# Broadcast rows by DMA, new step orders and an earlier flag load in a sparse graph-attention layer

## The edit

The six vectors are no longer loaded as one row of 1 x 1536 and spread over the partitions by three matmuls against a row of ones and three copies on ScalarE; one DMA on the queue of SyncE writes them to all partitions, behind the last half of the adjacency and ahead of w1 and w2. The waits on `tail_ready` become waits on `tail_in`, or go. All four lists of steps are made anew. SyncE reads the flag ahead of the last store, no longer behind the landing of all stores; TensorE's step `flags` and VectorE's `flags2` are now the last of their lists.

```diff
 TENSOR_STEPS = steps("""
-    qk_over:0 tail_over:0 prefix:0 own_kv:0 list:0 own_q:0 turn:0.0 own_kv:1 own_q:1 own_kv:2 turn:0.1 prefix:1
-    own_q:2 own_kv:3 turn:1.0 spread_T:0 list:1 own_q:3 qx:0 near_k:0.0 turn:0.2 rest_kv:0 spread_T:1 near_k:0.1
-    turn:1.1 near_v:0.0 turn:1.2 near_v:0.1 back:0 near_k:1.0 mxe:0 rest_kv:1 qx:1 ctx:0 prefix:2 near_v:1.0
-    near_v:1.1 near_k:1.1 turn:2.0 list:2 ctxT:0 turn:3.0 near_k:2.0 turn:2.1 back:1 wo:0 near_k:2.1 turn:2.2 mxe:1
...
-    wo:2 mxe:3 ff1:1.0 ff1:1.1 near_v:3.1 h1T:2 ctx:3 ff2:1 ctxT:3 ff1:2.0 wo:3 ff1:2.1 h1T:3 flags:0 ff2:2 ff1:3.0
-    ff1:3.1 ff2:3
+    qk_over:0 prefix:0 own_kv:0 list:0 own_q:0 own_kv:1 own_q:1 own_kv:2 turn:0.0 turn:0.1 prefix:1 own_q:2 own_kv:3
+    turn:1.0 spread_T:0 own_q:3 turn:0.2 rest_kv:0 list:1 spread_T:1 near_k:0.0 qx:0 turn:1.1 near_v:0.0 near_k:0.1
+    near_v:0.1 back:0 near_k:1.0 near_k:1.1 turn:1.2 mxe:0 rest_kv:1 qx:1 prefix:2 turn:2.1 near_v:1.0 list:2 turn:2.0
+    ctx:0 near_k:2.0 near_k:2.1 ctxT:0 spread_T:2 near_v:1.1 back:1 turn:3.0 turn:2.2 wo:0 mxe:1 rest_kv:2 qx:2
...
+    ff1:1.1 near_v:3.1 ctx:3 h1T:2 ff2:1 ctxT:3 ff1:2.0 wo:3 ff1:2.1 h1T:3 ff2:2 ff1:3.0 ff1:3.1 ff2:3 flags:0
 """)
 VECTOR_STEPS = steps("""
...
-    less:3 less_rest:3 nh:2 weigh_rest:3 weigh_near:3 ctxn:3 norm2:1 flags:0 norm1:3 nh:3 flags2:0 norm2:2 norm2:3
-    norm2b:3
+    norm1:2 less_rest:3 less:3 weigh_rest:3 norm2:0 nh:2 weigh_near:3 ctxn:3 norm2:1 norm1:3 nh:3 norm2:2 flags:0
+    norm2:3 norm2b:3 flags2:0
 """)
 GPSIMD_STEPS = steps("""
-    near:0.0 near:0.1 near:1.0 q_add:0 rest:0 own:0 near:1.1 q_add:1 q_bk:0 q_bk:1 near:2.1 rest:1 bias_x:0
-    rest_prod:0 near:3.0 near:2.0 weigh_own:0 add_rows:0 rest_prod:1 q_add:2 q_add:3 q_bk:2 own:1 rest:2 near:3.1
...
+    near:0.0 near:0.1 near:1.0 rest:0 q_add:0 q_bk:0 near:1.1 q_add:1 own:0 q_bk:1 rest_prod:0 rest:1 near:2.1 q_add:2
+    bias_b2:0 near:2.0 bias_x:0 weigh_own:0 near:3.0 q_bk:2 rest_prod:1 add_rows:0 rest:2 own:1 q_add:3 weigh_own:1
...
 """)
 LOADS = steps("""
-    adj:0.0 adj:0.1 wqkv:0 xT:0 adj:1.0 adj:1.1 adj:2.0 adj:2.1 wo:0 x_own:0 adj:3.0 adj:3.1 w1:0 w2:0
+    adj:0.0 adj:0.1 wqkv:0 xT:0 adj:1.0 adj:1.1 adj:2.0 adj:2.1 wo:0 x_own:0 adj:3.0 adj:3.1 tail:0 w1:0 w2:0
 """)
...
+            def load_tail(_):
+                sp.dma_start(tail_b[:, :], tail_rows.partition_broadcast(P)).then_inc(tail_in, 16)
...
-            for v in range(T):
+            for v in range(T - 1):
                 store(v)
+            sp.wait_ge(flag_ready, 1)
+            nf = sp.value_load(flag[0:1, 0:1], min_val=0, max_val=1)
+            store(T - 1)
             for i in range(2):
                 sp.wait_ge(out_stored[i], 16 * T // 2)
-            sp.wait_ge(flag_ready, 1)
-            nf = sp.value_load(flag[0:1, 0:1], min_val=0, max_val=1)
...
             def bias_b2(_):
 
-                pool.wait_ge(tail_ready, 3)
+                pool.wait_ge(tail_in, 16)
...
-            act.dma_start(rows[0:1, 2 * D:8 * D], tail_rows.unsqueeze(0)).then_inc(tail_in, 16)
...
-            def tail_out(_):
-                for i in range(3):
-                    act.wait_ge(rows_done, 2 + i)
-                    nc.scalar.copy(tail_b[:, 2 * i * D:2 * (i + 1) * D], tail_banks[i]).then_inc(tail_ready, 1)
...
-            def tail_over(_):
-                pe.wait_ge(tail_in, 16)
-                for i in range(3):
-                    nc.tensor.matmul(tail_banks[i], ones_r[0:1, :], rows[0:1, 2 * (i + 1) * D:2 * (i + 2) * D], start=True, stop=True).then_inc(rows_done, 1)
```

More of the change, by code:

```diff
@@ L27 @@
 TENSOR_STEPS = steps("""
-    qk_over:0 tail_over:0 prefix:0 own_kv:0 list:0 own_q:0 turn:0.0 own_kv:1 own_q:1 own_kv:2 turn:0.1 prefix:1
-    own_q:2 own_kv:3 turn:1.0 spread_T:0 list:1 own_q:3 qx:0 near_k:0.0 turn:0.2 rest_kv:0 spread_T:1 near_k:0.1
-    turn:1.1 near_v:0.0 turn:1.2 near_v:0.1 back:0 near_k:1.0 mxe:0 rest_kv:1 qx:1 ctx:0 prefix:2 near_v:1.0
-    near_v:1.1 near_k:1.1 turn:2.0 list:2 ctxT:0 turn:3.0 near_k:2.0 turn:2.1 back:1 wo:0 near_k:2.1 turn:2.2 mxe:1
-    spread_T:2 rest_kv:2 prefix:3 qx:2 near_v:2.0 list:3 turn:3.1 near_v:2.1 qx:3 ctx:1 h1T:0 spread_T:3 near_k:3.0
@@ L33 @@
-    ff1:0.0 back:2 ctxT:1 near_k:3.1 turn:3.2 mxe:2 wo:1 ff1:0.1 rest_kv:3 ctx:2 ff2:0 ctxT:2 h1T:1 near_v:3.0 back:3
-    wo:2 mxe:3 ff1:1.0 ff1:1.1 near_v:3.1 h1T:2 ctx:3 ff2:1 ctxT:3 ff1:2.0 wo:3 ff1:2.1 h1T:3 flags:0 ff2:2 ff1:3.0
-    ff1:3.1 ff2:3
+    qk_over:0 prefix:0 own_kv:0 list:0 own_q:0 own_kv:1 own_q:1 own_kv:2 turn:0.0 turn:0.1 prefix:1 own_q:2 own_kv:3
+    turn:1.0 spread_T:0 own_q:3 turn:0.2 rest_kv:0 list:1 spread_T:1 near_k:0.0 qx:0 turn:1.1 near_v:0.0 near_k:0.1
+    near_v:0.1 back:0 near_k:1.0 near_k:1.1 turn:1.2 mxe:0 rest_kv:1 qx:1 prefix:2 turn:2.1 near_v:1.0 list:2 turn:2.0
@@ L36 @@
+    ctx:0 near_k:2.0 near_k:2.1 ctxT:0 spread_T:2 near_v:1.1 back:1 turn:3.0 turn:2.2 wo:0 mxe:1 rest_kv:2 qx:2
+    near_v:2.0 near_v:2.1 turn:3.1 near_k:3.0 prefix:3 ctx:1 h1T:0 near_k:3.1 qx:3 list:3 ctxT:1 ff1:0.0 back:2
+    ff1:0.1 mxe:2 turn:3.2 wo:1 rest_kv:3 ctx:2 ff2:0 spread_T:3 ctxT:2 near_v:3.0 h1T:1 back:3 wo:2 mxe:3 ff1:1.0
+    ff1:1.1 near_v:3.1 ctx:3 h1T:2 ff2:1 ctxT:3 ff1:2.0 wo:3 ff1:2.1 h1T:3 ff2:2 ff1:3.0 ff1:3.1 ff2:3 flags:0
 """)
 SCALAR_STEPS = steps("""
-    tail:0 qk:0 own:0 turn:0.0 square:0.0 own:1 turn:0.1 own:2 turn:1.0 own:3 spread_T:0 qx:0 turn:0.2 rest_kv:0
@@ L39 @@
[L39 to L43, removed]
+    qk:0 own:0 turn:0.0 own:1 turn:0.1 own:2 turn:1.0 spread_T:0 turn:0.2 own:3 square:1.1 rest_kv:0 spread_T:1 qx:0
@@ new lines @@
+    turn:1.1 square:1.0 turn:1.2 exp_near:0 rest_kv:1 qx:1 exp_rest:0 turn:2.1 turn:2.0 square:2.0 ctxT:0 spread_T:2
+    turn:3.0 turn:2.2 exp_near:1 square:3.1 rest_kv:2 exp_rest:1 qx:2 root1:0 turn:3.1 square:0.0 h1T:0 qx:3 ctxT:1
+    ff1:0.0 exp_near:2 ff1:0.1 turn:3.2 exp_rest:2 root1:1 rest_kv:3 square:0.1 square:2.1 spread_T:3 ctxT:2 h1T:1
+    exp_rest:3 exp_near:3 ff1:1.0 root1:2 ff1:1.1 root2:0 square:3.0 h1T:2 ctxT:3 ff1:2.0 root1:3 ff1:2.1 h1T:3
+    root2:1 ff1:3.0 ff1:3.1 root2:2 root2:3
@@ L44 @@
 """)
 VECTOR_STEPS = steps("""
[L46 to L49, removed]
@@ L50 @@
-    bk_score:3 weigh_rest:1 nh:0 near_prod:2 index:3 rest_score:2 place:2 ctxn:1 near_score:2 max:2 less:2 less_rest:2
-    near_prod:3 weigh_near:2 norm1:1 weigh_rest:2 near_score:3 nh:1 rest_score:3 place:3 ctxn:2 norm2:0 max:3 norm1:2
-    less:3 less_rest:3 nh:2 weigh_rest:3 weigh_near:3 ctxn:3 norm2:1 flags:0 norm1:3 nh:3 flags2:0 norm2:2 norm2:3
-    norm2b:3
+    find:0.0 find:0.1 near_key:0 rest_keys:0 pairs:0 find:1.0 index:0 find:1.1 near_key:1 rest_keys:1 find:2.0
+    bk_score:0 pairs:1 find:2.1 near_key:2 rest_keys:2 index:1 find:3.0 rest_score:0 place:0 near_prod:0 bk_score:1
@@ new lines @@
+    near_score:0 max:0 less:0 find:3.1 less_rest:0 weigh_near:0 pairs:2 weigh_rest:0 near_prod:1 index:2 ctxn:0
+    rest_score:1 place:1 near_score:1 max:1 less:1 near_key:3 bk_score:2 weigh_near:1 less_rest:1 near_prod:2 norm1:0
+    rest_keys:3 bk_score:3 weigh_rest:1 nh:0 pairs:3 ctxn:1 rest_score:2 index:3 place:2 near_score:2 max:2 less:2
+    less_rest:2 weigh_near:2 norm1:1 weigh_rest:2 near_prod:3 nh:1 near_score:3 ctxn:2 rest_score:3 place:3 max:3
+    norm1:2 less_rest:3 less:3 weigh_rest:3 norm2:0 nh:2 weigh_near:3 ctxn:3 norm2:1 norm1:3 nh:3 norm2:2 flags:0
@@ L54 @@
+    norm2:3 norm2b:3 flags2:0
 """)
 GPSIMD_STEPS = steps("""
-    near:0.0 near:0.1 near:1.0 q_add:0 rest:0 own:0 near:1.1 q_add:1 q_bk:0 q_bk:1 near:2.1 rest:1 bias_x:0
-    rest_prod:0 near:3.0 near:2.0 weigh_own:0 add_rows:0 rest_prod:1 q_add:2 q_add:3 q_bk:2 own:1 rest:2 near:3.1
-    q_bk:3 bias_x:1 weigh_own:1 own:2 add_rows:1 rest_prod:2 rest:3 own:3 bias_b2:0 weigh_own:2 bias_x:2 add_rows:2
-    bias_x:3 rest_prod:3 residual:0 weigh_own:3 residual:1 add_rows:3 residual:2 residual:3 affine:0 affine:1 affine:2
+    near:0.0 near:0.1 near:1.0 rest:0 q_add:0 q_bk:0 near:1.1 q_add:1 own:0 q_bk:1 rest_prod:0 rest:1 near:2.1 q_add:2
@@ L60 @@
+    bias_b2:0 near:2.0 bias_x:0 weigh_own:0 near:3.0 q_bk:2 rest_prod:1 add_rows:0 rest:2 own:1 q_add:3 weigh_own:1
+    near:3.1 rest_prod:2 q_bk:3 own:2 add_rows:1 rest:3 own:3 residual:0 bias_x:1 weigh_own:2 add_rows:2 bias_x:2
+    rest_prod:3 weigh_own:3 add_rows:3 residual:1 bias_x:3 residual:2 residual:3 affine:0 affine:1 affine:2
 """)
 LOADS = steps("""
-    adj:0.0 adj:0.1 wqkv:0 xT:0 adj:1.0 adj:1.1 adj:2.0 adj:2.1 wo:0 x_own:0 adj:3.0 adj:3.1 w1:0 w2:0
+    adj:0.0 adj:0.1 wqkv:0 xT:0 adj:1.0 adj:1.1 adj:2.0 adj:2.1 wo:0 x_own:0 adj:3.0 adj:3.1 tail:0 w1:0 w2:0
@@ L94, in build @@
         w2 = sb("w2", [P, KF, D])
-        rows = sb("rows", [1, 8 * D])
+        rows = sb("rows", [1, 2 * D])
         qk_b = sb("qk_b", [P, 2 * D])
@@ L226, in build @@
         qk_bank = bank[7]
-        tail_banks = [bank[2], bank[3], bank[6]]
```

(15 more changed lines are left out.)

## What the kernel has to compute

```python
mask = adj.astype(jnp.float32) + jnp.eye(n, dtype=jnp.float32)      # 4096 x 4096, about 2 ones a row
q = (h @ Wq.T + bq).reshape(n, 8, 32)                               # k and v alike
scores = jnp.einsum('nhd,mhd->hnm', q, k) / jnp.sqrt(jnp.float32(32))
scores = jnp.where(mask[None, :, :] == 0, jnp.float32(-1000000000.0), scores)
attn = jax.nn.softmax(scores, axis=-1)
ctx = jnp.einsum('hnm,mhd->nhd', attn, v).reshape(n, 256)
h1 = _layer_norm(h + ctx @ Wo.T + bo, ln1_g, ln1_b)
ff = jax.nn.relu(h1 @ W1.T + b1) @ W2.T + b2                        # hidden size 1024
h2 = _layer_norm(h1 + ff, ln2_g, ln2_b)
```

## The kernel as it stood

| | us |
|---|---|
| median of 3 runs (lowest, highest) | 117.92 (117.32, 118.32) |
| the profiled execution | 118.64 |
| its span on the slowest core, core 1 | 116.8 |
| spans of the 8 cores | 112.6 to 116.8 |
| TensorE busy | 87.7 (75%) |
| VectorE, ScalarE, GpSimd busy | 69.8, 52.4, 47.6 |
| share of the chain that ended last: DMA, TensorE | 40%, 34% |
| a store of output rows, from issue to landing | 1.7 |

### Profiler output for the unedited kernel

The page is one execution under the profiler, slowest core; times in us unless marked ns, Lnnn a source line. Parts: engine busy times, 40 slices in busy tenths (PEclk is TensorE's granted clock), DMA queues, the critical chain, the costliest instruction groups (busy, mean ns, idle before and its releaser), DMA issues.

```text
span 116.8 us, 1554 instructions; the slowest of 8 cores (112.6 to 116.8 us)
## 1 busy us (share of the span) xinstructions
PE 87.7 (75%) x412; PEld 63.3 (54%) x412; DVE 69.8 (60%) x217; ACT 52.4 (45%) x135; POOL 47.6 (41%) x69
## 2 busy tenths in 40 slices
PE   0619709997847866892858998999999998999400
PEld 0113105662525445480734776968898896899200
DVE  2034583686998179993788998786762554040420
ACT  3102410085314134940563545875868967437200
POOL 4001202056821725676209927757045703910400
PEclk9999999999999999999999999999999999999975
DMA  3999999999999721993011002000000000010020
GB/s 46 295 245 251 330 334 344 321 324 298 321 262 238 226 77 36 314 344 122 0 45 51 0 3 45 0 6 0 0 0 0 0 6 0 20 70 0 6 98 8
DMA packets 3713, 14.85 MB, mean 127 GB/s; under 512 B 626, under 2 KB 1650, under 8 KB 2420
## 3 DMA queue, kind: packets, MB, share of 16 engines
q1 hardware_dynamic: 2976, 13.11, 35.8%
q0 software_dynamic: 576, 1.57, 5.6%
q10 hardware_dynamic: 148, 0.02, 0.2%
HBM read 14.17 MB, written 0.52 MB: 126 GB/s over the span
## 4 chain that ended last, share of the span: by engine, by line
DMA 40%; PE 34%; DVE 8%; SPq 5%; issue 4%; ACT 2%; POOL 1%; DVEq 0%; POOLq 0%
DMA adjb<-in_adj 29%; PE ps L1081 12%; PE ps L1068 11%; DMA work<-in_x,raw 8%; PE ps L1014 3%; DMA work<-in_x,idx 3%; SPq L306 3%; PE ps L1051 2%; DVE raw L654 2%; PE ps L1007 1%; PE ps L986 1%; DVE st L791 1%; SPq L312 1%; PE ps L997 1%; POOL work L386 1%
## 5 line engine op out<-in xcount | busy, mean ns | idle before, releaser
L654 DVE FIND_INDEX8 raw<-ones,adjb 128x8 uint32<-128x2056 int32 x8 | 18.4, 2294 | 0.0
L500 ACT ACTIVATE work<-adjb 128x2048 uint8<-128x2048 int32 x8 | 15.3, 1916 | 0.1
L1068 PE MATMUL ps<-h1T,w 128*128 128x128 f32 x128 | 15.3, 276 | 0.0
L1068 PEld LDWEIGHTS ps<-h1T,w 128*128 128x128 f32 x128 | 15.1, 192 | 0.2
L386 POOL DMA_INDIRECT work<-in_x,raw x4 | 4.2, 1052 | 18.2 <-DVE raw L654 17.9
L528 ACT COPY work<-ps 128x256 f32<-128x256 f32 x12 | 4.5, 376 | 15.4 <-PE ps L986 15.3
L986 PE MATMUL ps<-ident,work 128*128 128x128 f32 x24 | 5.0, 290 | 8.1 <-DMA work<-in_x,raw 4.0
L943 PE MATMUL ps<-wqkv,xTs 128*128 128x512 f32 x16 | 9.4, 718 | 0.0
L986 PEld LDWEIGHTS ps<-ident,work 128*128 128x128 f32 x24 | 2.9, 147 | 11.9 <-DMA work<-in_x,raw 5.2
L386 POOL DMA_INDIRECT work<-in_x,near_idx x4 | 4.1, 1017 | 12.5 <-DVE near_idx L674 9.1
L997 PE MATMUL ps<-wqkv,work 128*128 128x256 f32 x32 | 8.4, 386 | 0.8 <-ACT Vs L512 0.7
(11 more groups left out here) (136 smaller groups left out, 190.8 us busy)
## 6 DMA issues: line engine op xcount, KB each, us to landing
adjb<-in_adj SPq DMA_DIRECT2D x8, 1024.0 KB, 21.7
w<-in_w1T SPq DMA_DIRECT2D x1, 1024.0 KB, 7.2
w<-in_w2T SPq DMA_DIRECT2D x1, 1024.0 KB, 11.3
wqkv<-in_wqkvT SPq DMA_DIRECT2D x1, 768.0 KB, 13.9
xTs<-in_xT SPq DMA_DIRECT2D x1, 512.0 KB, 15.5
xr<-in_x_own SPq DMA_DIRECT2D x1, 512.0 KB
out_rows<-ob SPq DMA_DIRECT2D x4, 128.0 KB, 1.7
wo<-in_woT SPq DMA_DIRECT2D x1, 256.0 KB
```

The costliest lines, as they stand in the source:

```text
L500: nc.scalar.activation(junk, adjb[:, i * UW:i * UW + HALF], ACT.Square, accum_out=sq[:, i:i + 1]).then_inc(squared, 1)
L654: nc.vector.max_index(raw[:, t, b * FOUND:(b + 1) * FOUND], ones8[:, :], adjb[:, i * UW:(i + 1) * UW]).then_inc(found, 1)
L1068: ins = nc.tensor.matmul(dst[:, j * P:(j + 1) * P], w1[:, k, c * P:(c + 1) * P], h1T[:, k, :], start=(k == 0), stop=(k == KD - 1))
```

## Measured

New time over old: 1.039, so slower.

| | before | after |
|---|---|---|
| median of 4 runs (lowest, highest), us | 118.12 (117.32, 118.85) | 123.03 (122.01, 123.74) |
| ratio, with 95% interval | | 1.039 (1.028 to 1.050) |
| the profiled execution, us | 118.64 | 122.89 |
| its span on the slowest core, us | 116.8 (core 1) | 121.1 (core 5) |
| spans of the 8 cores, us | 112.6 to 116.8 | 116.0 to 121.1 |

The change made the kernel 3.9% slower. The page of the kernel after, core 5: the span, the busy times, and the clock and DMA rows in 40 slices of 3.03 us.

The account below looks back on a forecast made before the run. The prediction took the adjacency stream, then tile 2's first gather, then TensorE's remaining work and holes as the bound. It summed 117.9 - 2.5 (holes) + 0.6 (flag operations) = 116.0 us, range 113.6 to 118.6.

Parts of the forecast that it names:

- What bounds the kernel: Adjacency stream until 41.6 us, then tile 2's first gather; from 55.6 us TensorE's remaining work and the holes before it.
- The start-up work is off the path: Start of kernel: removed matmuls (5.48 us of TensorE, ending at 13.9 us) and ScalarE copies (0.59 us) save nothing.
- The broadcast lands at about 44.5 us: Behind the adjacency: 0.79 MB of broadcast rows take about 3 us at 250 to 300 GB/s, landing about 44.5 us.
- It should then land in 4 to 5 us rather than 9.4: Gather near 2.0, issued at 46 to 47 us ahead of the w1 load, lands in 4 to 5 us.
- Up to 6 us later: On GpSimd, rest 1 and near 2.1 come behind rest_prod 0, up to 6 us later than before.
- I count 2.5 us of the holes back: In the middle, TensorE's holes ahead of gather turns shrink by 2.5 us in total.
- the three holes: TensorE's holes worth having: 2.06 us, 2.40 us ahead of turn 2.0 and 1.26 us ahead of turn 2.2.
- the sum: Whole kernel: 117.9 us, minus 2.5 for holes, plus 0.6 for the flag's operations, gives 116.0 us.
- The operations add about 0.6 us: At the end, the flag's four small operations behind the last output row add about 0.6 us before the store.
- The rival: Later gathers of tiles 1 and 2 open some 3 us of TensorE hole: 119.3 us; 0.20 for over 1% slower.

## Review

### Why the prediction was wrong

The prediction was 116.0 us, faster; the kernel took 123.03 us for 118.12, a ratio of 1.039 (1.028 to 1.050). The main cause is the new orders of the steps. With the four orders of before put back (but for one step of GpSimd that needs the broadcast), and the broadcast by DMA and the early flag load kept, the kernel took 117.55 us against 117.30, a ratio of 1.000 (0.995 to 1.005). The new orders alone, with nothing else changed, gave 1.023 (1.015 to 1.031). The loss has two parts. With only the flag's steps put back where they were, the ratio was 1.022 (1.014 to 1.029), and with the other steps put back too, 1.000: that would be 1.7% for the late flag and 2.2% for the middle of the kernel, roughly, since the intervals of 1.039 and 1.022 barely overlap. The profiled executions put 1.2 us at the end and 2.2 us in the middle, on the mean of the cores. The ratios come from different chips, each against the kernel before on the same one.

A gather fetches 128 rows of x for GpSimd, and TensorE "turns" (transposes) them before it can use them; a hole is a time in which TensorE stands ahead of such a turn. near 2.0 is the gather of tile 2's first neighbours, near 2.1 that of its second neighbours.

- **What bounds the kernel: right.** The prediction said that the adjacency stream sets the start, and that behind it the end is set by TensorE's remaining work and the holes in front of it. From the start of the first `ff2` (the second product of the feed-forward part) to the last output row the slowest core took 33.5 us before and 33.6 after; all that was lost in the middle was lost before it, and that start moved from 78.3 to 81.7 us on the slowest core and from 76.3 to 78.5 on the mean of the eight. From 31 us to that start TensorE was idle 8.1 us for 7.1, and its lowered clock cost 3.4 us for 1.9.
- **The start-up work is off the path: right.** The matmuls that went had taken 5.48 us and the ScalarE copies with them went too, and nothing came of it.
- **The broadcast lands at about 44.5 us: right for its time, and its price stays open.** It landed at 44.9 us on the slowest core. With the orders of before, in which GpSimd needs it only later, the middle is as fast as before. In the changed kernel GpSimd's step that needs it stands just ahead of near 2.0, and on four of the eight cores it held that gather up by 0.95 to 1.91 us; with the flag's steps put back it was 3.87 us on the slowest core. What this adds to the 1.023 of the orders alone was not separated.
- **"It should then land in 4 to 5 us rather than 9.4": this step failed.** near 2.0 was issued at 46.6 us on the mean of the cores, as predicted (2.1 us later than before), but not ahead of the weights. The load of w1 waits for near 2.1, issued 3.2 us earlier on the slowest core; that one, with the DMA engines nearly free, landed in 3.3 us. So near 2.0 went out at 47.54 us, w1 at 47.58, and the gather took 8.75 us. On the four cores where GpSimd stood for the broadcast, w1 went out 0.9 us ahead of the gather; on only two cores did the gather have a lead, of 0.8 and 1.3 us. I had taken the later release of w1 for a gain and not timed the gather that releases it. With w1 and w2 held back until tile 2's third gather had landed, no core waited at that place, but the next gather took the collision, 8.25 us from issue to turn where one beside idle DMA engines took 3.27, and the kernel was slower still, 1.050.
- **"Up to 6 us later": too small.** near 2.1 came 6.4 us later on the mean of the cores, 9.8 on one. GpSimd's order puts it behind a product of tile 0 that needs results of TensorE and ScalarE, and GpSimd stood at that product for 5.8 to 10.5 us.
- **"I count 2.5 us of the holes back": wrong in sign.** Two of the three holes that it names did close: on the mean of the cores the one ahead of the turn of tile 1's third gather went from 1.9 us to nothing, and that of tile 2's third gather from 0.5 to nothing. But the hole ahead of the turn of near 2.0, 0 to 3.1 us before (mean 1.5), was 1.0 to 5.0 us (mean 2.8), and one ahead of the turn of tile 0's third gather, 0.1 us before, was 1.3: the new order of TensorE puts these turns ahead of products that stood in front of them before. With two such products, 1.4 us of work, put back in front of the turn of near 2.0, the hole there was 0.2 to 2.0 us and the kernel took 120.14 us against 117.30, four runs and no interval.
- **The clock was missing from the sum.** In the profiled executions it is the larger half of the middle's loss, 1.5 us beside 1.0 us of idle time. Behind the hole of 4.96 us the granted clock was 0.50, the level of 1.2 GHz, for 4.7 us in which TensorE was busy: eight matmuls took 3.62 us that take 1.99 at full clock. With the hole broken up by that 1.4 us of work the same stretch read 1.00. The Trainium skill, page "TensorE: Matmul & The Clock Gate", section "Part 1: The HAM clock gate", says that an idle array falls back to 1.2 GHz and that activity brings back 2.4 GHz; the trace agrees, with 0.50 behind the hole and 0.99 from 61 us on. The start-up matmuls that went do not explain it: in one execution each, with the new orders, the clock cost 2.4 us with them and 2.5 without.
- **"The operations add about 0.6 us" at the end: the term was too small.** From the last output row to the end the cores took 4.55 us before on the mean and 5.71 after, 1.16 us more. The load of the flag was meant to change places with the store at no cost. With the flag ready early it is a gain of 0.5 us (4.05 us); with the flag late, the store goes out 1.32 us behind its data, 0.50 us for the four operations and 0.82 us until the load is through. The late flag costs 1.6 us against the same load with an early flag. With the late flag and the load still behind the stores it was 5.64 us, so there is a price even where the store does not wait: there SyncE waited 2.6 to 3.1 us for TensorE's queue at the very end, for 0.2 us before. That every engine waits for the flag there is in the kernel's text; that this is the whole price was not tested.
- **The rival was near the outcome.** The prediction named later gathers that open a hole of some 3 us as the way to 119.3 us (its sum plus 3 us gives 119.0), and gave 0.20 to any result slower by over 1%. The hole came, on six of eight cores at over 2 us, but it had been over 2 us on three cores before; the halved clock and the flag came on top.

What stays open: how the 2.2% of the middle divide between the engines, and how much of it is the wait for the broadcast. With GpSimd's order alone new the ratio was 1.026, but there GpSimd also stood for the broadcast, on seven of eight cores; with GpSimd's order alone put back, and the flag early, it was 1.038, and with all new and the flag early 1.022. So the orders fit each other, and no single engine's is shown to be the cause. Moving the ready work ahead of that one turn, with the flag early, gave 1.015 (1.009 to 1.021) beside 1.022 (1.014 to 1.029) without it, and the intervals overlap. On the slowest core of that kernel TensorE stood 3.01 and 2.04 us ahead of two other turns, and ran at half clock behind both.

### What to carry to other kernels

In an engine that takes its steps in a fixed order, a step that waits for a gather is better placed behind work that is ready. Here a hole of 4.96 us on TensorE cost itself and then over two more, half of nearly five at half clock. One such place put right is not the whole: others were left here. The same goes for the engine that issues the gathers: here they stood behind a product, and behind a step that waited for a broadcast. A load released by a transfer's landing has to be timed from that landing, since the collision goes to whatever is issued then; here, holding the load back only moved the collision to the next gather. A value read from memory ahead of the last store is a gain only if it is ready before the store's data.

### What the runs showed of the hardware

- A gather of 128 rows beside the load of 2 MB of weights took 8.75 us (core 5 after), and another 3.27 us from issue to turn with that load not yet issued. The Trainium skill, page "DMA: Bandwidth & Descriptors", section "Queues, rings and completion order", says that each DMA engine takes turns between its queues packet by packet. That would slow a small gather that shares the engines with a large load; no run here shows the turns themselves.
- 0.79 MB spread to 128 partitions from one row of 6 KB, queued behind the adjacency, cost nothing that could be measured where no engine waited for it ahead of a gather: ratio 1.000 with it. It took 24.2 us from issue to landing in that queue.
- The granted clock did not fall behind every hole: on the slowest core before, one of 2.40 us left it at 1.00, while on core 5 after, one of 2.37 us was followed by a mean of 0.66 over 5 us.
